# One Trainium2 core, a graph network with switch experts: three pairs of expert weights issued two stages earlier, later pairs of the second matrix issued by ScalarE's queue

## What was changed

Three things change. First, memory: the two slots of `expert_w` are allocated early, and the tables and small inputs of `dense_graph` are carved out of them, as are `fold_w`, `prod` and `tmp` out of a tensor that the convolution has finished with. Second, of the four pairs that `route` loaded at its start, three are issued inside `gcn`: pair 0 at its start, pair 1 after the fourth load into `fold_w`, and pair 2 behind the loads of `lnw`. All loads into `fold_w`, and those of the attention vectors, now wait until line 648's products are done, since `fold_w` lies where their input was. `b1` moves behind the stores. Third, the loads that replace a second matrix (wo2 to wo6 of the list) are issued by ScalarE, after it has copied the tokens of the next pair.

```diff
@@ gcn, SyncE
         def _(sp):
+            load_pair(sp, ins, ring, 0)
+            sp.wait_ge(hw_done, T)
             for layer in range(2):
...
                     sp.dma_start(fold_w[:, j % FR, :], ins[f"L1_gnn_W{layer + 1}"].rearrange("(k p) n -> p k n", p=128)[:, k, :]).then_inc(fold_in[j % FR], 16)
+                    if j == FR:
+                        load_pair(sp, ins, ring, 1)
...
                 sp.dma_start(moe["lnw"][p0:p1], ins["L0_ffn_ln_w"].partition_broadcast(p1 - p0)).then_inc(moe["lnw_in"], 16)
+            sp.wait_ge(aggT_done, 6)
+            load_pair(sp, ins, ring, 2)
@@ gcn, memory
-        fold_w, prod = sb("fold_w", [128, FR, D]), sb("prod", [128, 2, D])
-        tmp = sb("tmp", [NT, 2, H])
+        f0 = T * H
+        fold_w = room[:, f0:f0 + FR * D].rearrange("p (i n) -> p i n", i=FR)
+        prod = room[:, f0 + FR * D:f0 + (FR + 2) * D].rearrange("p (i n) -> p i n", i=2)
+        tmp = room[:NT, f0 + (FR + 2) * D:f0 + (FR + 2) * D + 2 * H].rearrange("p (i h) -> p i h", i=2)
@@ route, SyncE
-            for j in range(SLOTS):
-                load_pair(sp, ins, ring, j)
-            sp.dma_start(g["b1"][:], ins["L1_gnn_b1"].rearrange("(k p) -> p k", p=128), allow_slow_non_contiguous=True).then_inc(g["b1_in"], 16)
+            load_pair(sp, ins, ring, 3)
             for t in range(0, T, 2):
                 sp.wait_ge(scaled, t + 2)
...
+            sp.dma_start(g["b1"][:], ins["L1_gnn_b1"].rearrange("(k p) -> p k", p=128), allow_slow_non_contiguous=True).then_inc(g["b1_in"], 16)
             sp.wait_ge(stored, LANDED * T // 2)
@@ experts, SyncE
                 if kind == "wi":
                     sp.wait_ge(up_done, q + 1)
-                else:
-                    sp.wait_ge(dn_done, 2 * q + 2)
-                load_pair(sp, ins, ring, j)
+                    load_pair(sp, ins, ring, j)
@@ experts, ScalarE
                 if q + 1 < PAIRS:
                     tokens(q + 1)
+                if q and ("wo", q - 1) in STREAM[:-SLOTS]:
+                    act.wait_ge(dn_done, 2 * q)
+                    load_pair(act, ins, ring, STREAM.index(("wo", q - 1)) + SLOTS)
@@ program
+                slots = [early.enter_context(nc.sbuf_tensor(f"expert_w{i}", [128, 2 * K * FF], F32)) for i in range(2)]
+                ring = expert_ring(nc, early, slots + [arena[:, T * D:T * D + 2 * K * FF], g["room"][:, 0:2 * K * FF]])
...
-                    low = graph_inputs(nc, dense, g["room"])
+                    low = graph_inputs(nc, dense, g["room"], slots[1])
...
-                    tab = edge_tables(nc, tables, low)
+                    tab = edge_tables(nc, tables, low, slots[0])
```

More of the change, by code:

```diff
@@ L169, with carve, sb, graph_inputs @@
 H_GCN = 256
-def graph_inputs(nc, c, room):
-    sb = lambda n, shape, dt=F32: c.enter_context(nc.sbuf_tensor(n, shape, dt))
+def carve(nc, c, slot, prefix):
+    taken = [0]
+    def sb(name, shape, dt=F32):
+        words = -(-math.prod(shape[1:]) * (2 if dt in (BF16, I16) else 4) // 32) * 8
+        if taken[0] + words > slot.shape[1]:
+            return c.enter_context(nc.sbuf_tensor(prefix + name, shape, dt))
+        flat = slot[:shape[0], taken[0]:taken[0] + words]
+        taken[0] += words
+        flat = (flat if dt == F32 else flat.bitcast(dt))[:, 0:math.prod(shape[1:])]
+        names = "abcd"[:len(shape) - 1]
+        return flat.rearrange(f"p ({' '.join(names)}) -> p {' '.join(names)}", **dict(zip(names, shape[1:]))) if len(names) > 1 else flat
+    return sb
+def graph_inputs(nc, c, room, slot):
+    sb = carve(nc, c, slot, "")
     g = {"wd": sb("c_wd", [128, K, R]), "wu": sb("c_wu", [R, D]), "bd": sb("c_bd", [96, 1]), "bu": sb("c_bu", [128, K]),
@@ L208, with edge_tables @@
 PACK = 512
[L211 to L216, removed]
+def edge_tables(nc, c, low, slot):
+    sb = carve(nc, c, slot, "g_")
+    A = sb("A", [EPC, 2, 4, HALF_GR, 128], BF16)
+    tab = {"A": A, "edge": sb("edge", [EPC, 5, NC_E + GR]), "dstf": sb("dstf", [EROWS, EG, EPC]), "srcf": sb("srcf", [EROWS, EG, EPC]), "hi": sb("hi", [EROWS, 2, EG, EPC]),
            "dlim": sb("dlim", [EROWS, 2, EG]), "lo_iota": sb("lo_iota", [EPC, 128], I16), "key_iota": sb("key_iota", [EPC, T, WIN], I16),
            "win_start": sb("win_start", [EPC, NWIN]), "chunk_no": sb("chunk_no", [EROWS, EG]), "zero_b": sb("zero_b", [EPC, 512], BF16),
-           "edge": sb("edge", [EPC, 5, NC_E + GR]), "wrest": sb("wrest", [EPC, NC_E]), "wb": sb("wb", [EPC, NC_E], BF16),
+           "wrest": sb("wrest", [EPC, NC_E]), "wb": sb("wb", [EPC, NC_E], BF16),
            "meets": sb("meets", [EROWS, EG, NWIN]), "part": sb("part", [EROWS, EG, NWIN]), "marks": sb("marks", [EROWS, 2, EG, NWIN]),
@@ L383, in dense_graph @@
         act_edges = sb("act_edges", [EPC, GR])
-        A = sb("A", [EPC, 2, 4, HALF_GR, 128], BF16)
+        A = tab["A"]
         G = low["spare"][:EPC, 0:GR * T * WIN // 2].bitcast(BF16).rearrange("p (r g n) -> p r g n", r=2, g=HALF_GR)
@@ L568, in _, with gcn @@
             copy_out(NWIN - 1, 6)
-def gcn(nc, ins, low, XT, MT, X, W, stat, ones, ps, g, early, XN, eps_col, moe):
+def gcn(nc, ins, low, XT, MT, X, W, stat, ones, ps, g, early, XN, eps_col, moe, ring):
     H = H_GCN
@@ L800, in expert_ring @@
 def expert_ring(nc, c, rooms):
-    own = c.enter_context(nc.sbuf_tensor("expert_w", [128, SLOTS - len(rooms), 2, K * FF], F32))
-    ring = {"w": [own[:, i, :, :] for i in range(SLOTS - len(rooms))] + [r.rearrange("p (i f) -> p i f", i=2) for r in rooms],
+    ring = {"w": [r.rearrange("p (i f) -> p i f", i=2) for r in rooms],
             "in": [new_sem(nc, c, f"expert_in{i}") for i in range(SLOTS)]}
@@ L2375, in program @@
                     tables.close()
-                    gcn(nc, ins, low, XT, MT, X, cst, stat, ones, ps, g, measured[0], XN, eps[:NT, 0:1], moe)
+                    gcn(nc, ins, low, XT, MT, X, cst, stat, ones, ps, g, measured[0], XN, eps[:NT, 0:1], moe, ring)
                 with ExitStack() as s:
-                    ring = expert_ring(nc, s, [arena[:, T * D:T * D + 2 * K * FF], g["room"][:, 0:2 * K * FF]])
                     route(nc, ins, cst, X, XN, XT, stat, eps[:NT, 1:2], moe, ps, normd, ring, g)
```

## The computation

```python
var = jnp.mean(jnp.square(x), axis=-1, keepdims=True)
normed = (x * jax.lax.rsqrt(var + EPS)) * ln_w
logits = jnp.einsum('bsd,de->bse', normed, w_router)
probs = jax.nn.softmax(logits, axis=-1)
expert_idx = jnp.argmax(probs, axis=-1)
...
expert_in = jnp.einsum('bsec,bsd->becd', dispatch, normed)   # at most 64 tokens per expert
h = jax.nn.relu(jnp.einsum('becd,edf->becf', expert_in, wi)) # wi: 16 x 768 x 384
expert_out = jnp.einsum('becf,efd->becd', h, wo)             # wo: 16 x 384 x 768
...
return x + router_prob * next_states
```

## Baseline

| what | value |
|---|---|
| median of 3 runs | 1712.66 us (1711.87 to 1713.43) |
| the profiled execution | 1712.41 us, of which its span is 1711.2 us |
| granted TensorE clock, mean over the span | 0.930 |
| PE busy | 1432.6 us, 84% of the span |
| DVE busy | 1016.9 us, 59% |
| ACT busy | 551.6 us, 32% |
| POOL busy | 208.0 us, 12% |
| moved by transfers | 102.47 MB, mean 60 GB/s |
| of it on SyncE's queue (q1) | 93.14 MB |
| of it on ScalarE's queue (q10) | 1.92 MB |

### Its profile

The page is one execution under the profiler, slowest core; times in us unless marked ns, Lnnn a source line. Parts: engine busy times, 40 slices in busy tenths (PEclk is TensorE's granted clock), DMA queues, the critical chain, the costliest instruction groups (busy, mean ns, idle before and its releaser), DMA issues. The chain is left out here.

```text
span 1711.2 us, 24706 instructions
## 1 busy us (share of the span) xinstructions
PE 1432.6 (84%) x8462; PEld 1107.7 (65%) x8463; DVE 1016.9 (59%) x1869; ACT 551.6 (32%) x1271; POOL 208.0 (12%) x324
## 2 busy tenths in 40 slices
PE   4898988999287479718888869999889999999997
PEld 3577776856143245417787845555568898898987
DVE  7588886267411459989999945612236452363254
ACT  2588880004310251115555531300022231231122
POOL 0122220400020000000000022000046103102100
PEclk8899998999589669959999989999989999999999
DMA  5000001021899713101212021000021001000011
GB/s 154 1 0 0 0 0 47 1 83 29 311 324 392 240 47 86 46 1 30 60 31 60 1 80 30 1 0 0 0 67 47 19 1 47 29 1 28 10 46 46
DMA packets 78374, 102.47 MB, mean 60 GB/s; under 512 B 33898, under 2 KB 58599, under 8 KB 77167
## 3 DMA queue, kind: packets, MB, share of 16 engines
q1 hardware_dynamic: 76242, 93.14, 18.0%
q0 software_dynamic: 1280, 6.29, 1.0%
q10 hardware_dynamic: 770, 1.92, 0.4%
HBM read 90.33 MB, written 11.01 MB: 59 GB/s over the span
## 5 line engine op out<-in xcount | busy, mean ns | idle before, releaser
L1517 PE MATMUL ps<-B,gat_room 125*125 125x97 f32 x1600 | 196.3, 279 | 76.1 <-DVE gat_room L1477 76.1
L1517 PEld LDWEIGHTS ps<-B,gat_room 125*125 125x125 f32 x1600 | 183.7, 191 | 89.1 <-DVE gat_room L1477 86.7
L513 PE MATMUL ps<-gat_room,g_A 125*128 125x250 bf16 x1600 | 182.7, 272 | 21.7 <-ACT g_A L547 21.7
L513 PEld LDWEIGHTS ps<-gat_room,g_A 125*128 125x128 bf16 x1600 | 153.0, 98 | 46.1 <-ACT g_A L547 29.7
L1270 DVE CUSTOM_DVE_ANT_0 g_junk<-g_srow,MN 125x1250 bf16<-125x1250 f32 x90 | 138.7, 1541 | 21.5 <-DMA g_srow<-ald 15.0
L547 ACT ACTIVATE g_A<-g_A,g_act_edges 125x128 bf16<-125x128 bf16 x400 | 127.7, 390 | 41.2 <-DVE g_A L472 41.2
L1472 ACT ACTIVATE gat_room<-gat_room,g_scol 125x1250 f32<-125x1250 f32 x80 | 106.9, 1338 | 103.7 <-DVE gat_room L1466 103.7
L1466 DVE SCALAR_TENSOR_TENSOR gat_room<-g_ab,g_scol 125x1250 f32<-125x1250 f32 x80 | 120.4, 1506 | 2.8 <-PE ps L1517 2.3
L1477 DVE SCALAR_TENSOR_TENSOR gat_room<-gat_room,CT 125x1250 f32<-125x1250 f32 x80 | 116.1, 1451 | 1.3 <-ACT gat_room L1472 1.3
L1459 PE MATMUL ps<-gat_room,A 128*125 128x384 f32 x240 | 80.2, 498 | 0.0
L1459 PE MATMUL ps<-gat_room,B 128*125 128x384 f32 x240 | 79.4, 495 | 0.0
(11 more groups left out here) (364 smaller groups left out, 2860.5 us busy)
## 6 DMA issues: line engine op xcount, KB each, us to landing
expert_w<-in_L_ffn_wi_dram SPq DMA_DIRECT2D x10, 1152.0 KB, 12.2
g_ab<-abd SPq DMA_DIRECT2D x9, 1093.8 KB
arena<-in_L_ffn_wo_dram SPq DMA_DIRECT2D x8, 1152.0 KB, 14.5
gat_room<-in_L_ffn_wi_dram SPq DMA_DIRECT2D x6, 1152.0 KB, 16.2
expert_w<-in_L_ffn_wo_dram SPq DMA_DIRECT2D x6, 1152.0 KB, 13.8
g_srow<-ald SPq DMA_DIRECT2D x9, 546.9 KB
c_fold_w<-in_L_gnn_W_dram SPq DMA_DIRECT2D x12, 384.0 KB, 5.1
gat_room<-in_L_gnn_W_dram SPq DMA_DIRECT2D x4, 1152.0 KB, 12.1
```

The costliest lines, as they stand in the source:

```text
L513: last = nc.tensor.matmul(sums[:, off:off + T * WIN], A[:, h, i, g, :], G[:, h, g, :], start=False, stop=True, skip_group_check=True)
L1517: last = nc.tensor.matmul(ps[:NT, bank, at:at + C + 1], P[:, i % PR, t * NT:(t + 1) * NT], hx[:, s, h, :], start=(s == 0 and t % GO == 0), ...
```

## Expected

It took `route` to wait for stores queued behind four weight pairs, and the experts to be bound by transfers. Terms -18.5 + 0.2 + 0.1 + 1.0 = -17.2 us turned 1712.66 into 1695.5, range 1690 to 1703.

## Timing with the edit

The kernel now needs 0.78% less time.

The changed kernel takes 1698.59 us (median of 7 runs, 1696.36 to 1706.31). The kernel before took 1712.66 us beside it (7 runs, 1709.71 to 1714.69). The ratio, taken over all these runs, is 0.9922 with a 95% interval of 0.9904 to 0.9939: faster by 14.1 us in the medians. 1695.5 had been predicted, in a range of 1690 to 1703.

The account below looks back on a forecast made before the run.

Parts of the forecast that it names:

- The early pairs: In `route`: three pairs fewer ahead of the stores, 7.08 MB at 383 GB/s, win 18.5 us (16.8 to 20.0).
- Pairs 0, 1 and 2 in `gcn`: Loads moved into `gcn`: pair 0 costs nothing, pair 1 0.2 us (up to about 1.5), pair 2 0.1 (at most 0.5).
- the margin of 1 us: In `gcn`: the fifth `fold_w` piece, queued behind pair 1, lands at about 364.5; VectorE wants it at 365.55.
- the rival of late folds: In `gcn`: pair 1 delays VectorE's folds, line 774 up to 5 us later, 1700.5 us; chance 0.08.
- The ring's length: In the experts: the split leaves the bytes unchanged, 30.90 MB, so the stage keeps its length to the last byte.
- the rival in which two queues move less: In the experts: the ring at 237 GB/s takes 130 us instead of 78, time near 1747; chance 0.04.
- The ending: After the ring's last byte: changed landing order of the last matrices costs +1.0 us, range -1.7 to +1.9.
- the 7.2 us: End of the experts after the last byte: 13.4 us of TensorE work after wi7, with only wo7 (6.2 us) following.
- The rival of the clock: In the experts: longer pauses slow both products of each pair, adding about 6 us over six rounds, 1701.5; chance 0.11.
- The sum: Whole kernel: -18.5 + 0.2 + 0.1 + 1.0 = -17.2 us, from 1712.66 to 1695.5.
- The forecast of faster: Whole kernel: faster 0.94, same 0.02, slower 0.04.

Follow-up runs that it names:

- e3: Changed kernel with each ring entry loaded half by SyncE (first expert of the pair), half by ScalarE (second); 1699.26 us, ratio 0.9903.
- e4: Changed kernel plus twelve unused TensorE products ahead of the wait for the last first matrix; 1697.06 us, ratio 0.9899.
- e1: Changed kernel with every ring load back on SyncE's queue, three pairs still early; 1696.04 us, ratio 0.9904.
- e2: Kernel before with only the second matrices' refills moved to ScalarE's queue, no pair early; 1717.37 us, ratio 1.0024.
- e6: e1 with the fourth pair (pair 3) issued behind the stores of token rows instead of ahead; 1695.8 us, ratio 0.9907.
- e5: Changed kernel with pair 2 back at the start of routing, so two pairs early instead of three; 1705.81 us, ratio 0.9965.
- e8: Changed kernel, split kept, with contiguous pieces of 9216 bytes for both matrices, as in e7; 1694.64 us, ratio 0.9898.
- e7: e1 with each partition taking neighbouring matrix rows, in pieces of 9216 bytes, and strided turns to match; 1692.05 us, ratio 0.9881.
- e9: e7 with pair 3 issued behind the stores, as in e6; 1689.6 us, ratio 0.9855.

## Afterwards

### Why the prediction held, and where it was off

**The early pairs: right, a little too large.** The step "7.08 / 0.383 = 18.5 us" measured 17.04, inside its bounds of 16.8 to 20.0. What remained, 6.20 MB from about 433 to 450 us, ran at some 360 GB/s and not at 383, between the taken rate and the 346 of the lower bound, and the gather followed it by 3.4 us where 2.85 were taken. Other runs with this `route` needed 24.68 (e3), 25.46 (e4) and 25.49 us (e1), so the three pairs are worth 16.1 to 17.0, and the lower end of that lies under the bound. The first gather came at 453.75, 452 to 455 being announced, and the first store at 432.31, 434 to 435 being announced. TensorE idles 8.54 us ahead of the first turn; about 7 was announced.

**Pairs 0, 1 and 2 in `gcn`: no cost was seen, and one of 0.3 could not have been.** +0.3 in all was taken; `route` starts 0.76 earlier, and line 774 1.72. But e2, which has the `gcn` of the kernel before, is 0.93 and 1.71 earlier at the same places, and the kernels with early pairs start `route` anywhere from 427.04 (e6) to 430.75 (e5). So neither difference can be put down to the change. What the trace does show is that the fifth fold found its piece: the margin of 1 us on which this rested held, and the rival of late folds is out.

**The ring's length: right.** "This stage keeps its length up to the last byte": 79.8 us against 80.0, at 397 GB/s between 496 and 506. So the rival in which two queues move less is out. What the prediction quotes from the Trainium skill (DMA: Bandwidth & Descriptors, Rules for kernel authors), that spreading transfers over several engines brings no bandwidth, agrees. What it drew from that, that the split is worth nothing, does not hold: it cost 4.0 us in e2.

**The ending: the step that was mis-sized.** +1.0 was taken, between -1.7 and +1.9; it measured +4.16 (103.95 against 99.79), outside the bounds. The mechanism was half seen. The prediction said that with two queues "wo6 travels beside wi7 and may be in before it", and that is what happened. But the 7.2 us that it counted from the last byte to the end are 13.4 less 6.2, and both were off. "Only wo7 (6.2 us) follows wi7" measured 3.9: TensorE starts on wi7 at 542.5, and the last data are in at 546.4. The rows before could have warned, since the two matrices behind wi7 took 10.8 us there (553.5 to 564.3) and not 12.4, twice 6.2. And TensorE's work from wi7 on took 15.24 us instead of 13.4, because that `up`, after a pause of 7.33 us, took 6.11 instead of 4.09. So 11.3 us follow the last byte. That wo6 came in ahead of wi7, and so early, is the work of its long rows: they take two thirds of the bytes as long as both queues have work (798 packets beside 799). The stretch from the first gather to the last `down`, announced at 99 to 102, became 103.95.

The experiments bear this out: e2 finds the same cost without the early pairs (+4.0 us in the median), e8 removes the long waits by equal rows alone, and e4 removes one slow product and gets 1.77 us back behind it. The rival of the clock came true in two pairs, not in all six that its 6 us had been worked out for. It was worked out from waits ahead of each product, but in the trace before they begin only at 521 us.

**The sum.** Up to the last `down`: -0.76 - 17.04 + 4.16 = -13.64, where -17.2 had been predicted. The 0.76 cannot be put down to the change. In the median the kernel gained 14.1; as its runs spread over 10 us, that this lies so close to the sum of one trace is in part luck. The forecast of faster was right because the term that was off is small beside the route.

### What to carry to other kernels

A load that depends on nothing belongs where the queue is idle, ahead of the stretch in which a store of results waits behind it; its worth is about its bytes over the measured rate, until the computing of that stretch ends last: here 16.1 to 17.0 us for three pairs, and 2.8 for a fourth that would have had 6.2 by its bytes. Before a stream of transfers is split over two queues, look at the rows on both: where they take turns packet by packet, the queue with the longer rows takes more of the bytes, and what is needed first should not be on the other. When a stage moves its bytes at a full share and the time is theirs, the length of a row is the next thing to try.

### What the runs showed of the chip beyond that

**Longer rows move faster at the same full share**: 388 to 396 GB/s with rows of 1536 and 3072 B in the seven windows of 10 us from 470 to 540 of e1; with 9216 B 414 to 427 in six of the same windows of e7, and 390 in the second.

**A product's duration after a pause is not settled by the pause's length.** In e3 products took 5.78 to 5.79 us after pauses of 1.97 to 2.39, while in the same trace one after 1.96 and one after 2.71 took 4.09:

```profile
525.99 5.78 PE L1113 MATMUL ps<-gat_room,A 128*64 128x384 f32 x24 [1.98 <-DMA gat_room<-in_L_ffn_wi_dram]
...
545.84 4.09 PE L1133 MATMUL ps<-arena,A 128*64 128x384 f32 x24 [2.71 <-DMA arena<-in_L_ffn_wo_dram]
```

In e9 it was 5.79 after 1.55. In e3 the granted clock was 0.70 in the mean over the slow product at 499.87, with 1.00 in the pause ahead of it, and 1.00 over the product at 545.84; over the two slow ones of e9 it was 0.70 and 0.71, with 1.00 in their pauses. So in these three cases the clock fell only after the product had begun. Why one falls and another does not stays open.

**The last layer's time differs between executions that do the same work in it.** From the end of the last `down` to the end of the span it was 1139.9 us before, 1139.7 in e1, but 1142.7 in the changed kernel's profile and 1146.7 in e6. Windows of 10 us at the start of the last layer's products, first of the changed kernel, then of e1:

```profile
1246.00:1256.00 10.00, 10.00 (x44) 5.17 (x43) 0.00 (x0) 1.34 (x2) 5.30 (x9) 0.81 0.62 154
```

```profile
1242.00:1252.00 10.00, 10.00 (x54) 6.10 (x53) 0.00 (x0) 1.80 (x3) 5.32 (x8) 0.99 0.63 145
```

TensorE is busy all the time in both, and makes 44 products in the one and 54 in the other, at a granted clock of 0.81 and 0.99. In half-microsecond windows the changed kernel's clock is at 0.50, the 1.2 GHz level, until 1249.5 and at 1.00 from 1250 on, in e1 at 0.50 until 1242.0 and at 1.00 from 1242.5 on; ahead of both TensorE had idled 6.2 us. The same products, up to the first on `a_wh`, took 12.98 us in the one and 11.46 in the other, which is half of the 3.0 us between these two executions. Such falls are probably a part of the spread of one kernel's runs (up to 10 us), but only one execution of each kernel was traced. Differences under 3 us between the kernels here were therefore read from the traces of the stages and not from the times. What sets the clock in an execution was not tried.
